# A two-layer graph block on 16 batches: the loop unrolled in full, the order of work on every engine rewritten, more buffers

**Profiler page.** One profiled execution on the slowest core, in us unless ns is written; L12 is line 12 of the kernel. 1 busy time (PEld: TensorE's weight loads), 2 busy tenths in 40 slices (PEclk: granted clock), 3 DMA queues, 4 the chain that ended last, 5 costly groups with the idle time before them and its releaser, 6 DMA issues.

```text
span 172.1 us, 3571 instructions
## 1 busy us (share of the span) xinstructions
PE 150.1 (87%) x964; PEld 117.4 (68%) x964; DVE 139.4 (81%) x338; ACT 111.4 (65%) x212; POOL 117.3 (68%) x141
## 2 busy tenths in 40 slices
PE   0029699899999999999999999999999999997931
PEld 0017477587887777787877887878787878875710
DVE  0263776979898989899999999898989897988641
ACT  3071546768595959595959686877778696954420
POOL 2335383888787878878787787878787878847420
PEclk9999969999999999999999999999999999999996
DMA  4997999460362718080907272535435352020222
GB/s 117 344 319 240 316 289 318 119 231 0 76 228 63 248 28 274 10 277 20 270 34 225 80 206 99 151 154 136 169 80 225 91 214 61 0 61 2 65 61 61
DMA packets 21671, 25.64 MB, mean 149 GB/s; under 512 B 928, under 2 KB 11936, under 8 KB 21664
## 3 DMA queue, kind: packets, MB, share of 16 engines
q1 hardware_dynamic: 20544, 25.17, 47.0%
q10 hardware_dynamic: 1120, 0.39, 0.9%
HBM read 21.37 MB, written 4.19 MB: 149 GB/s over the span
## 4 chain that ended last, share of the span: by engine, by line
PE 78%; issue 7%; POOL 5%; DVE 4%; DMA 2%; ACT 1%; POOLq 1%; DVEq 0%
PE agg_ps_l L261 18%; PE v_ps_l L278 16%; PE agg_ps_l L267 16%; PE v_ps_l L283 9%; PE deg_ps L318 5%; PE h_ps L333 4%; PE deg_ps L310 4%; PE h0T_ps L326 4%; PE h_ps L340 4%; DMA x_all<-in_x_dram 2%; DVE mask L504 1%; POOL rstd L617 1%; POOL nT_lo_l L636 1%; ACT expT_l L438 1%; POOLq L75 1%
## 5 line engine op out<-in xcount | busy, mean ns | idle before, releaser
L636 POOL TENSOR_TENSOR nT_lo_l<-nT_l,nT_hi_l 128x512 fp32r<-128x512 f32 x32 | 41.8, 1305 | 25.1 <-ACT nT_hi_l L430 19.3
L261 PE MATMUL agg_ps_l<-mask,h_hi 128*128 128x512 f32 x128 | 37.9, 419 | 0.1
L267 PE MATMUL agg_ps_l<-mask,h_lo 128*128 128x512 f32 x128 | 35.6, 401 | 0.0
L624 POOL TENSOR_TENSOR h_lo<-h,h_hi 128x512 fp32r<-128x512 f32 x16 | 25.3, 1582 | 13.5 <-ACT h_hi L415 13.5
L504 DVE TENSOR_SCALAR mask<-adj_in 128x1024 fp32r<-128x1024 int32 x32 | 28.3, 925 | 0.1
L267 PEld LDWEIGHTS agg_ps_l<-mask,h_lo 128*128 128x128 f32 x128 | 24.4, 193 | 4.8 <-DVE h_lo L481 0.2
L261 PEld LDWEIGHTS agg_ps_l<-mask,h_hi 128*128 128x128 f32 x128 | 23.6, 196 | 4.9 <-issue 0.5
L430 ACT ACTIVATE nT_hi_l<-nT_l 128x512 fp32r<-128x512 f32 x32 | 20.1, 629 | 9.6 <-DVE nT_l L488 9.5
L408 ACT ACTIVATE h<-x_all,shift,rstd 128x128 f32 (+1 forms) x64 | 26.2, 482 | 0.0
L630 POOL TENSOR_TENSOR h1T_lo<-h1T,h1T_hi 128x512 fp32r<-128x512 f32 x16 | 23.7, 1483 | 2.1 <-ACT h1T_hi L425 2.1
L438 ACT ACTIVATE expT_l<-v_ps_l,bias 128x512 f32<-128x512 f32 x32 | 21.8, 682 | 4.4 <-PE v_ps_l L283 3.7
(11 more groups left out here) (55 smaller groups left out, 261.4 us busy)
## 6 DMA issues: line engine op xcount, KB each, us to landing
adj_in<-in_adj_dram SPq DMA_DIRECT2D x16, 1024.0 KB, 5.8
out_dram<-out_sb SPq DMA_DIRECT2D x16, 256.0 KB, 2.4
x_all<-in_x_dram SPq DMA_DIRECT2D x2, 256.0 KB, 5.8
x_all<-in_x_dram SPq DMA_DIRECT2D x1, 512.0 KB, 11.6
weights<-in_L_gnn_w_rel_dram ACTq DMA_DIRECT2D x2, 128.0 KB, 4.9
weights<-in_L_gnn_w_root_dram ACTq DMA_DIRECT2D x2, 64.0 KB, 6.5
bias_in<-in_L_gnn_b_dram ACTq DMA_DIRECT2D x2, 0.5 KB, 6.8
x_all<-in_x_dram SPq DMA_DIRECT2D x1, 0.5 KB, 15.6
```

Source lines behind the costliest of these rows:

```text
L261: nc.tensor.matmul(agg_ps[layer][:], h_hi[:, k, :], mask[b.parity][:, k, :], start=(k == 0), stop=False)
L267: mm = nc.tensor.matmul(agg_ps[layer][:], h_lo[:, k, :], mask[b.parity][:, k, :], start=False, stop=(k == K - 1))
L624: nc.gpsimd.tensor_tensor(h0_lo[:], h0[:], h0_hi[:].bitcast(F32), ALU.subtract).then_inc(h0_lo_done, 1)
L636: nc.gpsimd.tensor_tensor(nT_lo[layer][:], nT[layer][:], nT_hi[layer][:].bitcast(F32), ALU.subtract).then_inc(n_lo_done[layer], 1)
```

**Old kernel.**

| | before |
|---|---|
| time, median of 3 runs | 172.07 us (171.44 to 173.64) |
| span of the profiled execution (its own time) | 172.1 us |
| TensorE (PE) busy | 150.1 us, 87% |
| VectorE (DVE) busy | 139.4 us, 81% |
| ScalarE (ACT) busy | 111.4 us, 65% |
| GpSimd (POOL) busy | 117.3 us, 68% |
| SyncE DMA queue, share of 16 engines | 47.0% |
| shares of the chain of waits | PE 78%, issue 7%, POOL 5%, DVE 4%, DMA 2% |

**Task.**

```
h = maximum(layernorm(x), 0)                     # x: 16 x 512 x 128, f32
mask = (adj == 1)                                # adj: 16 x 512 x 512, int32
deg = maximum(mask.sum(axis=1), 1)
def conv(h, w_rel, w_root, b):
    agg = einsum('bij,bid->bjd', mask, h) / deg
    return h @ w_root + b + agg @ w_rel[1]
h = elu(conv(h, w_rel1, w_root1, b1))
h = elu(conv(h, w_rel2, w_root2, b2))
out = x + h
```

**Modification.** All steps, -5 to 19, are written out; the loop and the batch numbers held in registers are gone. The masks and the degree rows have four buffers, the adjacency matrix three, and most tiles between the stages two. SyncE's queue loads everything, x one batch at a time and the weights between the first adjacency matrices. The lists of every engine are new: TensorE now aggregates and multiplies layer 0 of batch s + 1 in one step, and both stages of layer 1 of batch s - 1 too; the transposes of h0 and the sum of the degrees are done a step ahead (batch s + 2).

```diff
-    FIRST, LAST = -2, BATCHES + 1
-    X_CHUNKS = [(0, 1), (1, 2), (2, LOOP_FIRST + 2), (LOOP_FIRST + 2, BATCHES)]
+    STEPS = range(-5, BATCHES + 4)
+    ADJ, MASKS, TWO = 3, 4, 2
-        adj_in = [sb(f"adj_in{i}", [P, K, N], I32) for i in range(2)]
-        mask = [sb(f"mask{i}", [P, K, N], F32R) for i in range(2)]
-        h0 = sb("h0", [P, K, D], F32)
+        adj_in = sbs("adj_in", ADJ, [P, K, N], I32)
+        mask = sbs("mask", MASKS, [P, K, N], F32R)
+        h0 = sbs("h0", TWO, [P, K, D], F32)
...
# SyncE
+            load_x(0)
+            load_adj(0)
+            load_x(1)
+            load_weights(0)
+            load_adj(1)
+            load_x(2)
+            load_weights(1)
+            load_adj(2)
+            load_x(3)
+            load_x(4)
+            for s in STEPS:
+                if has(s + 3) and s + 3 >= ADJ:
+                    load_adj(s + 3)
+                if has(s + 5) and s + 5 > 4:
+                    load_x(s + 5)
+                if has(s - 3):
+                    store(s - 3)
# TensorE, one step (each piece stands under `if has(batch)`)
+                    aggregate_hi(1, s - 1, h1_hi, h1_hi_done)
+                    aggregate_hi(0, s + 1, h0_hi, h0_hi_done)
+                    aggregate_lo(1, s - 1, h1_lo, h1_lo_done)
+                    spread_rdeg(s + 1)
+                    aggregate_lo(0, s + 1, h0_lo, h0_lo_done)
+                    transpose_h2(s - 2)
+                    transpose_h0(s + 2)
+                    root_hi(1, s - 1, h1T_hi, h1T_hi_done)
+                    transpose_h1(s)
+                if s + 1 == 0:
+                    multiply_empty_relation(0)
+                    multiply_empty_relation(1)
+                    root_hi(0, s + 1, h0T_hi, h0T_hi_done)
+                    rel_hi(1, s - 1)
+                    sum_degrees(s + 2)
+                    root_lo(0, s + 1, h0T_lo, h0T_lo_done)
+                    root_lo(1, s - 1, h1T_lo, h1T_lo_done)
+                    rel_lo(1, s - 1)
+                    rel_hi(0, s + 1)
+                    rel_lo(0, s + 1)
# ScalarE
+                    round_h1(s - 1)
+                    normalise(s + 2)
+                    exp(1, s - 2)
+                    exp(0, s)
+                    round_h1T(s - 1)
+                    copy_rdeg(s + 1)
+                    round_n(1, s - 1)
+                    round_h0(s + 2)
+                    round_n(0, s + 1)
+                    round_h0T(s + 2)
+                if s + 2 == 0:
+                    round_weights(0)
+                    round_weights(1)
# VectorE
+                    add_x(s - 3)
+                    clamp_degree(s + 1)
+                    rest_h1(s - 1)
+                    mean_and_variance(s + 3)
+                    invert_degree(s + 1)
+                    rest_h0T(s + 1)
+                    expm1(1, s - 2)
+                    expm1(0, s)
+                    elu(1, s - 2, h2T)
+                    divide_by_degree(1, s - 1)
+                    elu(0, s, h1T)
+                    divide_by_degree(0, s + 1)
+                    make_mask(s + 2, 0)
+                    make_mask(s + 2, 1)
+                    statistics(s + 4)
# GpSimd
+                    rest_h0(s + 1)
+                    inverse_deviation(s + 3)
+                    rest_h1T(s - 1)
+                    rest_n(1, s - 1)
+                    rest_n(0, s + 1)
```

More of the change, by code:

```diff
@@ L42 @@
 EPS = 1e-5
[L43 to L54, removed]
 def graph_block_kernel(nc, x, adj, w_rel1, w_root1, b1, w_rel2, w_root2, b2, out):
@@ L77, in sb, with sbs @@
             return ctx.enter_context(nc.sbuf_tensor(name, shape, dt))
+        def sbs(name, count, shape, dt):
+            return [sb(f"{name}{i}", shape, dt) for i in range(count)]
         def psum(name, shape, dt):
@@ L114, in graph_block_kernel @@
[L114 to L119, removed]
+        block_stats = sbs("block_stats", TWO, [P, K, 6], F32)
+        mean_var = sbs("mean_var", TWO, [P, K, 2], F32)
+        var_eps = sbs("var_eps", TWO, [P, K], F32)
+        neg_mean = sbs("neg_mean", TWO, [P, K], F32)
+        rstd = sbs("rstd", TWO, [P, K], F32)
@@ new lines, in graph_block_kernel @@
+        shift = sbs("shift", TWO, [P, K], F32)
+        h0 = sbs("h0", TWO, [P, K, D], F32)
+        h0_hi = sbs("h0_hi", TWO, [P, K, D], F32R)
+        h0_lo = sbs("h0_lo", TWO, [P, K, D], F32R)
+        h0T_hi = sbs("h0T_hi", TWO, [P, N], F32R)
+        h0T_lo = sbs("h0T_lo", TWO, [P, N], F32R)
+        h1_hi = sbs("h1_hi", TWO, [P, K, D], F32R)
+        h1_lo = sbs("h1_lo", TWO, [P, K, D], F32R)
+        h1T = sbs("h1T", TWO, [P, N], F32)
+        h1T_hi = sbs("h1T_hi", TWO, [P, N], F32R)
+        h1T_lo = sbs("h1T_lo", TWO, [P, N], F32R)
@@ L120, in graph_block_kernel @@
+        h2T = sbs("h2T", TWO, [P, N], F32)
         expT = [sb(f"expT_l{i}", [P, N], F32) for i in range(2)]
-        nT = [sb(f"nT_l{i}", [P, N], F32) for i in range(2)]
-        nT_hi = [sb(f"nT_hi_l{i}", [P, N], F32R) for i in range(2)]
-        nT_lo = [sb(f"nT_lo_l{i}", [P, N], F32R) for i in range(2)]
+        nT = [sbs(f"nT_l{i}_", TWO, [P, N], F32) for i in range(2)]
+        nT_hi = [sbs(f"nT_hi_l{i}_", TWO, [P, N], F32R) for i in range(2)]
+        nT_lo = [sbs(f"nT_lo_l{i}_", TWO, [P, N], F32R) for i in range(2)]
@@ L124, in graph_block_kernel @@
         deg = sb("deg", [P, K], F32)
         rdeg = sb("rdeg", [P, K], F32)
-        rdeg_row = [sb(f"rdeg_row{i}", [P, N], F32) for i in range(2)]
-        out_sb = [sb(f"out_sb{i}", [P, K, D], F32) for i in range(2)]
+        rdeg_row = sbs("rdeg_row", MASKS, [P, N], F32)
+        out_sb = sbs("out_sb", TWO, [P, K, D], F32)
         agg_ps = [psum(f"agg_ps_l{i}", [P, N], F32) for i in range(2)]
@@ L135, in graph_block_kernel @@
         deg_ps = psum("deg_ps", [P, N], F32)
-        x_loaded = [sem(f"x_loaded{i}") for i in range(len(X_CHUNKS))]
-        adj_loaded = [sem(f"adj_loaded{i}") for i in range(2)]
-        out_stored = [sem(f"out_stored{i}") for i in range(2)]
+        x_loaded = [sem(f"x_loaded{i}") for i in range(BATCHES)]
+        adj_loaded = [sem(f"adj_loaded{i}") for i in range(ADJ)]
+        out_stored = [sem(f"out_stored{i}") for i in range(TWO)]
         weights_loaded = [sem(f"weights_loaded_l{i}") for i in range(2)]
         constants_set = sem("constants_set")
+        ident_zeroed = sem("ident_zeroed")
         rstd_prep = sem("rstd_prep")
         rstd_done = sem("rstd_done")
[L145 to L148, removed]
         h0_done = sem("h0_done")
         h0_hi_done = sem("h0_hi_done")
+        h0_lo_done = sem("h0_lo_done")
         h0T_hi_done = sem("h0T_hi_done")
+        h0T_lo_done = sem("h0T_lo_done")
+        h1_hi_done = sem("h1_hi_done")
+        h1_lo_done = sem("h1_lo_done")
         h1T_hi_done = sem("h1T_hi_done")
+        h1T_lo_done = sem("h1T_lo_done")
+        n_done = [sem(f"n_done_l{i}") for i in range(2)]
         n_hi_done = [sem(f"n_hi_done_l{i}") for i in range(2)]
+        n_lo_done = [sem(f"n_lo_done_l{i}") for i in range(2)]
+        exp_done = [sem(f"exp_done_l{i}") for i in range(2)]
+        expm1_done = [sem(f"expm1_done_l{i}") for i in range(2)]
+        h_done = [sem(f"h_done_l{i}") for i in range(2)]
+        agg_done = [sem(f"agg_done_l{i}") for i in range(2)]
+        linear_done = [sem(f"linear_done_l{i}") for i in range(2)]
         weights_hi_done = sem("weights_hi_done")
-        h1_hi_done = sem("h1_hi_done")
-        rdeg_row_done = sem("rdeg_row_done")
-        exp_done = [sem(f"exp_done_l{i}") for i in range(2)]
+        weights_lo_done = sem("weights_lo_done")
+        empty_relation_done = sem("empty_relation_done")
+        bias_done = sem("bias_done")
         mask_done = sem("mask_done")
@@ L160, in graph_block_kernel @@
         stats_done = sem("stats_done")
+        deg_summed = sem("deg_summed")
         deg_done = sem("deg_done")
         rdeg_done = sem("rdeg_done")
[L163 to L174, removed]
+        rdeg_spread = sem("rdeg_spread")
+        rdeg_row_done = sem("rdeg_row_done")
         h0_transposed = sem("h0_transposed")
@@ L177, in graph_block_kernel @@
         h2_transposed = sem("h2_transposed")
-        rdeg_spread = sem("rdeg_spread")
-        def exists(batch):
-            return not isinstance(batch.value, int) or 0 <= batch.value < BATCHES
+        out_done = sem("out_done")
         def wait(eng, semaphore, count):
-            if not isinstance(count, int) or count > 0:
+            if count > 0:
                 eng.wait_ge(semaphore, count)
[L189 to L206, removed]
         def x_block(b, k):
-            return x_all[:, bass.ds(b.value * K + k, 1), :]
+            return x_all[:, b * K + k, :]
         block = ctx.enter_context(nc.Block())
@@ L228, in store @@
-            def store(b):
[L229 to L241, removed]
@@ L242, in _, with load_x, load_weights @@
-            for stored in out_stored:
-                sp.wait_ge(stored, 16 * BATCHES // 2)
+            def load_x(b):
```

(227 more changed lines are left out.)

262 lines of the change are left out of this document (74 added, 188 removed).

**Estimate beforehand.** The prediction took TensorE to bound the middle, with VectorE close behind and gains only at the ends. Fill 26 + 14 steps x 8.9 + drain 17 = 167.6, put at 167 us with more overlap in the fill; range 161 to 172.5.

**Outcome.** Change in run time: +9.1%.

The changed kernel takes 188.81 us (186.98 to 189.54, 4 runs) against 172.41 us in the same runs of the kernel before: a ratio of 1.0915, 95% interval [1.0814, 1.1015]. It is 9% slower. The profiled execution took 189.54 us, with a span of 187.7 us.

The account below looks back on a forecast made before the run.

Parts of the forecast that it names:

- TensorE bound the kernel before: Middle of the run: TensorE binds, busy for all of 20 us at a granted clock of 1.00; steps of 8.98 us.
- the matmuls would be untouched: All steps: the change keeps every matmul and all work of the other engines, so buffers and order can do little mid-run.
- about 17 us would be left for the drain: End of the run: drain falls from 19.0 to 17 us, with layer 0 finished earlier but the last batch's chain remaining.
- The forecast of 26 us until the first full step: Start of the run: a chain through the first two batches puts step 1, the first full one, at about 26 us.
- the forecast's first marks: Start of the fill: x and the mask arrive by about 10 us, the second layer's weights at about 13 us.
- I put a step at 8.9 us: Middle of the run: each of 14 full steps takes 8.9 us, against 8.98 before, as TensorE binds.
- VectorE's 8.5 us of work: Middle of the run: VectorE, busy 18.95 of 20 us, needs 8.5 us a step, so no order goes much below.
- The mean of 0.93 us a half: VectorE's mask, made last in its step after layer 0's division, was taken as 2 x 0.93 us.
- The way to the other side: TensorE's sum of degrees waits 0.6 us for a late mask in 14 steps: 175 us; slower by over 2%, chance 0.17.

**Why the prediction was wrong.**

**The main cause of the measured outcome.** The new order made VectorE build each batch's two mask halves at the moment when GpSimd computes the two rests of n. In the middle of the run the two halves then took 1.50 and 1.77 us, where they took 1.00 and 0.68 before and take 0.66 to 0.69 each (1.28 us a pair) with nothing of GpSimd's size in their way. That is the loss: with only the masks moved to another place in VectorE's list, beside GpSimd's short operations, the kernel took 168.26 us instead of 188.81, and with GpSimd's rest of n cut to 4 columns and every order kept it took 168.27. The first edit also takes the mask from behind the division, and the second gives GpSimd less to do; what both take away is this collision, and each brought the masks to about 1.3 us a pair. That GpSimd then has less to do is not the gain: in the whole changed kernel TensorE's matmuls waited for GpSimd for 0.4 us and its weight loads for 1.5. Nor is the clock behind the longer step: from 60 to 140 us the granted clock was 1.00, the upper of its two levels (2.4 GHz), in all three kernels. (By the ratios to the kernel before, 1.0915 against 0.988 and 0.986, the gain is about 18 us rather than the 20.5 between the medians, which were not taken in the same runs.)

The trace shows how the two engines hold each other up: not by sharing at half speed, but in turns, the later one standing still. In one step of the changed kernel the first rest of n, begun first, takes its 1.28 us and ends at 118.89. The first mask half, begun under it, ends 0.57 us later; the second rest, begun before that, 1.13 us after the half; and the second half, begun under the second rest, 0.55 us after it. So each takes about its own time, less a little overlap, from the end of the one before it, and its recorded duration (1.50, 1.73 and 1.77 us) holds the time that it stood. The Trainium skill, SBUF — State Buffer, section "Who interferes with whom", states that VectorE in a two-port mode, which `tensor_scalar` can enter, and GpSimd lock each other out for the whole of an instruction, the later one standing still. The trace agrees: the masks and GpSimd's rests both grow (a pair of rests 2.98 against 2.54 us), and of VectorE's large groups only its two `tensor_scalar` groups from SBUF to SBUF changed by more than 0.5 us between the kernels. No run here shows the port itself.

**From slow masks to a slow step.** The collision cost a step of the middle 1.38 us: it takes 10.04 us in the changed kernel and 8.66 with GpSimd's rest of n cut. It did so by two routes. VectorE's own list grew longer than TensorE's work: with the sum of the degrees moved to the end of TensorE's step, and the masks still slow, VectorE was busy for 20.00 of 20 us and a step took 9.18 us, 0.52 more than 8.66. The other 0.86 came from a ring that the early sum closed: mask, sum of the degrees, the six products behind it, the next step's aggregations, the spreading and copying of the degree row, division by the degree, and only then the next mask, each in its engine's fixed order. With masks of 3.2 us the ring takes 10.04 us and is the longest thing in the kernel; with masks of 1.3 us it is, worked out from that, about 1.9 us shorter, below TensorE's 8.66, and costs nothing. With the rest of n cut and the sum left where it was, TensorE waited for no mask from 60 to 140 us. The split between the two routes rests on one run, the one with the sum moved alone, whose 174.06 us says that this gives back 14.8 us (12.8 by the ratios).

**Point by point.** That TensorE bound the kernel before, and that the matmuls would be untouched, was right: it was busy for 150.1 us before and 152.1 after. That about 17 us would be left for the drain was right (16.8). The forecast of 26 us until the first full step was short: 31.3 in the changed kernel, 28.7 with the masks moved. So about half of that error goes with the masks' place: a pair of masks in the fill of the changed kernel took 3.27 us under GpSimd too. The rest was not taken apart, but it lies behind the forecast's first marks, which held (the first mask by about 10 us, the second layer's weights at about 13): in the changed kernel the first mask was done at 10.6 us, and ScalarE began on those weights at 13.5.

The step that failed is the one for the middle: "I put a step at 8.9 us", with TensorE as the bound and VectorE's 8.5 us of work, read from its busy time before, as what any order would need ("so no order goes much below that"). The durations of VectorE's operations were taken over as if they belonged to the operation. They belonged to the order: with the new order VectorE's work was 9.45 us of a step that took 10.04, and with the masks moved 7.4 us of a step that took 8.66, so the 8.5 was neither kept nor a floor. The mean of 0.93 us a half hid halves from 0.68 to 1.77 us in the kernel before, because the order before put a pair partly into a gap of GpSimd's (in the middle the first half met GpSimd and took 1.00 us, the second began in the gap and took 0.68).

With the masks moved the kernel takes 168.3 us, 1 us from the forecast of 167. That closeness is in part luck: the terms are then 28.7 + 14 x 8.57 + 16.6 = 165.3 us against 26 + 14 x 8.9 + 17, so a fill 2.7 us longer stands against steps 4.6 us shorter, and the sum is that of a span, 1.8 us below the time of the same execution.

**The way to the other side** that the prediction named, TensorE standing at the sum of the degrees before a late mask, 0.6 us a step, was the right place. In the changed kernel it stood 1.18 us there in every step of the middle. The reason given, that the mask comes last in VectorE's step, was only half of it: with the same place and fast masks (GpSimd's rest of n cut) there was no such wait in the middle.

**The other parts of the change** (no loop, more buffers, another order of loads) did not cost the time: all are still in the kernel of 168.26 us, which is about 1% faster than the one before (0.9879, interval [0.9768, 0.999]). Which of them brings that gain was not tried.

**What to carry to other kernels.**

When the order of work changes on two engines, check which operations will now stand beside each other, VectorE's SBUF-to-SBUF `tensor_scalar` against GpSimd's above all: a spread between the least and the longest time of one shape (0.68 to 1.77 us here) says that its mean is a property of the old order. Put such operations where the other engine has only short ones to do; here that was one piece of VectorE's list moved, and 168.3 us instead of 188.8. And where an engine waits in every step, follow the ring of waits through all engines before moving the one that waits: moving the sum alone helped by 14.8 us, but left VectorE, with its slow masks, busy all the time.

**What the runs showed of the hardware.**

A VectorE `tensor_scalar` on 128x1024, int32 to fp32r, took 0.66 us at the least and 1.77 at the most in the same kernel, by what GpSimd did meanwhile. GpSimd paid too: its subtraction on 128x512 took 1.27 to 1.31 us with the masks moved away from it and up to 1.74 us when it began under a mask, and an operation on 128x4 went from 0.20 to 0.55 or 0.65 us. VectorE's operations that read one side from PSUM (the divisions, rests and ELUs) hardly moved: 0.68 to 0.69, 0.67 to 0.69 and 0.74 to 0.75 us from the least to the longest in the changed kernel, though some of them stood beside GpSimd's subtractions.
